# Attention of an audio tower: the last count and the mask on VectorE instead of GpSimd

### What does this kernel compute?

```python
def _L0_attn_ref(x, w_qkv, w_proj, b_proj):
    HEADS, TOPK = 12, 100
    ...
    attn = jnp.einsum('bhnd,bhmd->bhnm', q, k) * SCALE
    kth = jax.lax.top_k(attn, TOPK)[0][..., -1:]
    attn = jnp.where(attn >= kth, attn, -jnp.inf)
    attn = jax.nn.softmax(attn, axis=-1)
    out = jnp.einsum('bhnm,bhmd->bhnd', attn, v)
    ...
```

### What does the change do?

GpSimd's `a_above` goes away with its tiles and semaphores. VectorE compares each of a unit's eight tiles with its threshold itself, with an accumulator that gives the number above, two tiles at a time between the wide operations of the second slot. The starting operations of the youngest unit, which stood there, move to the third slot beside those of the rank.

```diff
@@ GpSimd
                 pool.wait_ge(qk_set, n + 1)
-                ge(pool, halfsum_set, n - 4)
                 ge(pool, s_ps, UH * (n - 1))
...
-            def a_above(u):
-                ...
-                pool.wait_ge(step_set, n + 3)
-                ge(pool, p_set, UH * (n - 1))
-                ge(pool, halfsum_set, n)
-                carry()
-                for t in range(UT):
-                    ins = pool.tensor_scalar(mk[:, m, t, :], s_sb[:, ub, t, 0:N],
-                                             thr[:, (m + 4) % 2, 3, t:t + 1], None, ALU.is_ge)
-                ins.then_inc(mk_set, 1)
-                pool.wait_ge(mk_set, n + 1)
-                ge(pool, bad_set, n)
-                pool.tensor_tensor(halfsum, mk[:, m, :, 0:N // 2], mk[:, m, :, N // 2:N],
-                                   ALU.add).then_inc(halfsum_set, 1)
             def a_period(b, g, p):
-                if unit(b, g, p, 4):
-                    a_above(unit(b, g, p, 4))
@@ VectorE
-                def number():
-                    dv.wait_ge(halfsum_set, n + 1)
-                    carry(6)
-                    short.mark(dv.tensor_reduce(above, halfsum, AX.X, ALU.add))
+                def numbers(two):
+                    if two == 0:
+                        dv.wait_ge(step_set, n + 3)
+                        carry(6)
+                    for t in (2 * two, 2 * two + 1):
+                        short.mark(dv.tensor_scalar(mk[:, m, t, :], s_sb[:, ub, t, 0:N],
+                                                    thr[:, (m + 4) % 2, 3, t:t + 1], None, ALU.is_ge, ALU.add,
+                                                    accum_out=above[:, t:t + 1]))
...
-                return number, ranks, squares, farthest, outside
+                return [lambda two=two: numbers(two) for two in range(4)], (ranks, squares, farthest, outside)
@@ a_period on VectorE
-                rank_of = a_rank(last) if last else idle
+                count, (ranks, squares, farthest, outside) = a_rank(last) if last else (idle, idle[:4])
...
-                a_top(old, 1, start)
-                a_top(old, 2, rank_of)
+                a_top(old, 1, (count[0], count[1], count[2], count[3], ranks))
+                maxima, distance, guess, bounds, started = start
+                ...   # squares_and_maxima: squares() and maxima(); the next two likewise
+                a_top(old, 2, (squares_and_maxima, farthest_and_distance, outside_and_guess, bounds, started))
```

More of the change, by code:

```diff
@@ L237, in build @@
         above = own([P, UT], late)
-        halfsum = own([P, UT * N // 4], late).bitcast(mybir.dt.bfloat16).rearrange("p (t n) -> p t n", t=UT)
         way = own([P, UT], late)
@@ L341, in build @@
         qz_set, pads_set = sem("qz_set"), sem("pads_set")
-        mk_set, halfsum_set = sem("mk_set"), sem("halfsum_set")
         gelu_set = sem("gelu_set")
@@ L444, in _ @@
             a_pad(unit(0, 0, 0, 0))
-            def carry():
-                pool.tensor_tensor(carrier[0:1, 3:4], carrier[0:1, 2:3], carrier[0:1, 2:3], ALU.add)
-            def a_above(u):
[L452 to L455, removed]
-                pool.wait_ge(step_set, n + 3)
-                ge(pool, p_set, UH * (n - 1))
-                ge(pool, halfsum_set, n)
-                carry()
-                for t in range(UT):
-                    ins = pool.tensor_scalar(mk[:, m, t, :], s_sb[:, ub, t, 0:N],
-                                             thr[:, (m + 4) % 2, 3, t:t + 1], None, ALU.is_ge)
-                ins.then_inc(mk_set, 1)
-                pool.wait_ge(mk_set, n + 1)
-                ge(pool, bad_set, n)
-                pool.tensor_tensor(halfsum, mk[:, m, :, 0:N // 2], mk[:, m, :, N // 2:N],
-                                   ALU.add).then_inc(halfsum_set, 1)
             def a_period(b, g, p):
-                if unit(b, g, p, 4):
-                    a_above(unit(b, g, p, 4))
                 if unit(b, g, p, -1):
@@ L1429, in a_period, with squares_and_maxima, farthest_and_distance, outside_and_guess @@
                     divide(0, b - 2, bank[5], pv_ps, 12 * (b - 1))
-                a_top(old, 1, start)
-                a_top(old, 2, rank_of)
+                a_top(old, 1, (count[0], count[1], count[2], count[3], ranks))
+                maxima, distance, guess, bounds, started = start
+                def squares_and_maxima():
+                    squares()
+                    maxima()
+                def farthest_and_distance():
+                    farthest()
+                    distance()
+                def outside_and_guess():
+                    outside()
+                    guess()
+                a_top(old, 2, (squares_and_maxima, farthest_and_distance, outside_and_guess, bounds, started))
                 if g == 0 and has(b + 1):
```

### Where does the old version spend its time?

The page is one execution under the profiler, slowest core; times in us unless marked ns, Lnnn a source line. Parts: engine busy times, 40 slices in busy tenths (PEclk is TensorE's granted clock), DMA queues, the critical chain, the costliest instruction groups (busy, mean ns, idle before and its releaser), DMA issues. The chain is left out here.

```text
span 2834.0 us, 41038 instructions
## 1 busy us (share of the span) xinstructions
PE 2251.7 (79%) x11650; PEld 1893.4 (67%) x11650; DVE 1809.2 (64%) x6540; ACT 1347.3 (48%) x3978; POOL 742.2 (26%) x929
## 2 busy tenths in 40 slices
PE   7656676666666666666469999999999899999999
PEld 3446565556556555655457777777888678888888
DVE  3378888888888878898756666664444333433333
ACT  1587687776767767777322232321111122222222
POOL 0144344343444534443402212210000011111110
PEclk9877676776767666776559999999999899999999
DMA  4000000000000000000020000000000000000000
GB/s 107 1 1 1 2 1 1 1 1 1 1 1 1 1 1 1 1 1 1 1 68 1 1 0 0 0 1 1 0 0 0 1 4 7 6 6 6 6 6 9
DMA packets 8941, 17.45 MB, mean 6 GB/s; under 512 B 1910, under 2 KB 7772, under 8 KB 8284
## 3 DMA queue, kind: packets, MB, share of 16 engines
q1 hardware_dynamic: 5920, 12.28, 1.6%
q10 hardware_dynamic: 2848, 3.46, 0.4%
HBM read 12.27 MB, written 3.07 MB: 5 GB/s over the span
## 5 line engine op out<-in xcount | busy, mean ns | idle before, releaser
L967 ACT ACTIVATE late<-arena,late 125x250 bf16<-125x250 f32 x1152 | 562.9, 498 | 133.6 <-DVE late L1282 133.6
L624 PE MATMUL bank<-w_ident,late 125*125 125x125 f32 x768 | 200.6, 406 | 388.2 <-DVE late L1389 387.5
L624 PEld LDWEIGHTS bank<-w_ident,late 125*125 125x125 f32 x768 | 153.9, 281 | 407.4 <-DVE late L1389 404.9
L1511 DVE TENSOR_TENSOR pair<-pair,arena 128x500 f32<-128x500 f32 x192 | 172.7, 905 | 354.8 <-PE bank L758 297.8
L461 POOL TENSOR_SCALAR pair<-arena,late 125x250 bf16<-125x250 f32 x384 | 370.1, 978 | 0.0
L638 PEld LDWEIGHTS bank<-vaug,late 125*125 125x125 f32 x1536 | 265.1, 251 | 99.4 <-ACT late L977 85.1
L604 PE MATMUL bank<-late 128*125 128x251 f32 x768 | 296.5, 529 | 21.5 <-POOL late L441 18.1
L638 PE MATMUL bank<-vaug,late 125*125 125x17 f32 x1536 | 253.6, 302 | 58.1 <-ACT late L977 58.0
L758 PE MATMUL bank<-late,pair 128*125 128x192 f32 x1536 | 274.8, 332 | 0.0
L758 PEld LDWEIGHTS bank<-late,pair 128*125 128x125 f32 x1536 | 246.6, 187 | 30.5 <-issue 21.9
L1062 ACT ACTIVATE pair<-bank 128x500 f32<-128x500 f32 x192 | 104.0, 585 | 293.6 <-PE bank L736 282.4
(11 more groups left out here) (173 smaller groups left out, 4786.1 us busy)
## 6 DMA issues: line engine op xcount, KB each, us to landing
out_h<-osb ACTq DMA_DIRECT2D x16, 187.5 KB
late<-in_d SPq DMA_DIRECT2D x1, 2304.0 KB, 13.6
arena<-in_frames SPq DMA_DIRECT2D x1, 1562.5 KB
late<-in_d SPq DMA_DIRECT2D x1, 1536.0 KB, 6.6
w_b_d<-in_b_d SPq DMA_DIRECT2D x1, 1152.0 KB
w_a_qk<-in_a_qk SPq DMA_DIRECT2D x1, 768.0 KB
w_b_g<-in_b_g SPq DMA_DIRECT2D x1, 768.0 KB
w_b_u<-in_b_u SPq DMA_DIRECT2D x1, 768.0 KB
```

The lines of the kernel that those rows point to most:

```text
L624: ins = pe.transpose(bank[4][0:P, kh * N + half * P:kh * N + half * P + P], p_sb[:, s % 2, half, kh * P:kh * P + P], ident[0:P, 0:P])
L967: ins = sc.activation(junk[:, t, :], s_sb[:, ub, t, 0:N], ACT.Sign, bias=thr[:, (n_par(u) + k + 1) % 2, k, t:t + 1], scale=-1.0, accum_out ...
L1511: dv.tensor_tensor(hid[:, s % 2, :, :], gl[:, s % 2, :, :], c, ALU.mult).then_inc(hid_set[1], 1)
```

### What were the times without the change?

| what | value |
|---|---|
| median of 3 runs | 2838.53 us (2834.61 to 2839.3) |
| the profiled execution's own time, its span | 2835.78 us, 2834.0 us |
| TensorE busy | 2251.7 us (79%) |
| VectorE busy | 1809.2 us (64%), 6540 instructions |
| ScalarE busy | 1347.3 us (48%) |
| GpSimd busy | 742.2 us (26%) |
| in the stretch of 200 to 1300 us (first attention) | VectorE 941.36 of 1100 us, ScalarE 817.53, TensorE 734.33, GpSimd 476.25 |

### Did it help?

Run time stayed within half a per cent, up by 0.46%.

| | before | after |
|---|---|---|
| median, 7 runs each | 2836.77 us (2833.12 to 2839.3) | 2849.7 us (2845.98 to 2851.97) |
| span of the profiled execution | 2834.0 us | 2847.9 us |
| VectorE busy, 200 to 1300 us | 941.36 us | 963.85 us |
| GpSimd busy, 200 to 1300 us | 476.25 us | 65.98 us |

The changed kernel takes 1.0046 of the time before, interval 1.0034 to 1.0057: 0.5% slower. The second stage begins with the same reciprocal at 1449.81 us before and 1462.69 us after, 12.9 us later, out of 13.9 us by which the two profiled spans differ: the loss arises in the first attention. TensorE's granted clock, 0.71 before and 0.69 after from 200 to 1300 us, hardly moved.

A forecast was written before the change was run, and what follows sets the result against it. VectorE was taken to pace the first attention; -3.5 + 3.3 + 0.5 = +0.3 us per unit over 48 units, about +12 us, gave 2850 us, between 2798 and 2882, with chance 0.50 for slower.

The forecast's parts named there:

- The gains: VectorE, first attention: reduce, wait for GpSimd's halves and slowing beside GpSimd removed, 3.5 us per unit.
- The reduce: VectorE, end of each unit's count: the reduce of GpSimd's half sums goes, 1.19 us per unit.
- The wait before it: VectorE's idle time until GpSimd's halves are added goes, 1.58 us per unit.
- The slowing: VectorE's two-input products and second-slot mask operation run slowly beside GpSimd; most of this goes, 0.75 us per unit.
- The cost of the comparisons: VectorE: eight added comparisons with an accumulator at about 0.41 us each, 3.3 us per unit.
- The rival: VectorE's comparisons run at two elements per cycle, 0.28 us each, 2.2 in all; faster by over 0.2% had chance 0.36.
- The flag wait: VectorE's wait for the flag, 0.84 us, grows by about 0.5 us per unit.
- the step that called the wait a cost of moving the start: Start in third slot delays ScalarE's first count, then copy, TensorE's product and flag; about 0.5 us more flag wait.
- its own strongest rival: Comparisons at two elements per cycle, flag no later: -1.3 us per unit, 2776 us; with the flag later 2800 us.

### Why was the prediction right?

**The main cause.** VectorE sets the pace of this stage, and before a unit's first slot it waits for the flag, a check value that it sends through TensorE and reads back. That wait grew from 37.7 to 77.3 us over the 48 units, and this turned a gain into a loss of 12.9 us. The rest of the change was a gain: with the flag's small TensorE product moved ahead in TensorE's queue, which removes the wait in both kernels, the same change made the kernel 22.8 us faster (2790.67 to 2767.91 us). That much is shown by runs. Why the wait grew is read from traces.

**The gains, forecast 3.5 us per unit.** The forecast took away three things: VectorE's reduce of GpSimd's half sums, the wait for them, and the slowing of VectorE's two-input operations beside GpSimd. The reduce gave 1.11 us start to start (forecast 1.19, its duration). The wait before it was 83.6 / 48 = 1.74 us over all units (forecast 1.58, from a stretch without the start of the stage). The slowing gave 44.8 / 48 = 0.93 us (forecast 0.75). Together 3.8 us. That GpSimd's work was the reason for the slowing was shown by putting it back with its result unread: the 125x250 products went from 472 to 575 ns and the time rose by 103 us, 2.1 us per unit. That is more than 0.93, since in the kernel before some 61 of the 95 us of GpSimd's two-input sums fell into time in which VectorE was idle, mostly waiting for them. The Trainium skill, SBUF — State Buffer, section "Who interferes with whom", says that a VectorE instruction with two SBUF inputs contends with a GpSimd instruction that reads SBUF, and that the later one fully blocks. Beside GpSimd's sum the trace agrees, a 16-element product took 1.89 us beside 1.86 us of GpSimd. Beside GpSimd's comparisons, which read SBUF too, it agrees in part: the mask operation was stalled there by up to 0.3 us, but 16-element products took their usual 0.22 us in the kernel before (a row is in the last section), and the measurement decides.

**The cost of the comparisons, forecast 3.3 us.** It was 3.13 us: 0.39 us each between starts, with the accumulator read, where the forecast had 0.41. The rival, comparisons at twice the rate and 0.28 us each, did not happen. Doing each comparison twice took 3000.5 us in one run, 145 us more and 0.38 us each, so nothing of them fell into a wait. The same page of the Trainium skill, same section, excludes the form of tensor_scalar that writes out its accumulator from the 2-port modes; no run here makes this comparison without it.

**The flag wait, forecast +0.5 us.** It grew by 0.82 us, from 0.79 to 1.61 us per unit. The forecast gave as reason that the start (the first operations on the youngest unit, among them a maximum of 2.2 us), moved from the second slot of a period to the third, delays ScalarE's first count, with the copy, TensorE's product and the flag behind it. That delay is in the trace (the count waited 1.75 us for the start), but it is only about half of the growth, and the step that called the wait a cost of moving the start failed: with the start back in the second slot the wait was 2.7 us and the kernel 1.0194 of the time before. What the forecast left out is that the chain to the flag begins with the last product of the second slot, and that VectorE's third and fourth slots have to be as long to hide it. Over all units the chain took 12.1 us before and 12.5 us after, 0.4 us more; the two slots took 11.2 us before, with the wait for GpSimd and the reduce in them, and 10.8 us after, 0.4 us less. With the start back both shrank, the chain to 11.1 us and the slots to 8.3 us. So part of the wait and the reduce that the change removed had covered the chain to the flag; the start, moved to where they had stood, filled most of that room and kept the loss down.

**The sum.** Forecast -3.5 + 3.3 + 0.5 = +0.3 us per unit; by the traces -3.8 + 3.13 + 0.82 = +0.2, and the measured 12.9 us are 0.27. The three errors, 0.3, 0.2 and 0.3 us, nearly cancel, so that the forecast 2850 us came so close to the measured 2849.7 us is in part luck. The forecast gave "slower" no more than 0.50, and its range began at 2798 us, above the 2776 us of its own strongest rival; a forecast that took that rival in would have had a wider range.

### What carries over to other kernels?

A wait that a change removes may be the cover of a longer chain that ends at the next wait: measure that chain from where it starts against the work that runs beside it, before counting the gain. When work moves onto the pacing engine, keep its slots balanced against the chains that start in them; here moving one unit's starting operations, some 2.5 us of VectorE's time, by a slot was worth 42 us. And look at what stands ahead of a tiny result in an in-order queue: moving one product of one column up in TensorE's queue was worth 81 us in the changed kernel (1.0046 to 0.976 of the time before), six times the change itself.

### What did the runs show of the hardware?

- A VectorE operation with two inputs of 16 elements took 1.89 us, the length of the two-input GpSimd operation beside it (1.86 us), against 0.22 us otherwise. The length of the stall is GpSimd's, so a tiny operation can lose as much as a large one.
- GpSimd's one-input comparisons, 0.9 us each, stalled VectorE less, and not always: the mask operation of 125x500 took up to 962 ns in the kernel before against a median of 670, but the 94 products of 16 elements that began inside such a comparison took 223 ns on average, the others 225. One of them, beside two comparisons of which the first ends at 850.48:

```profile
849.58 2.04 POOL L461 TENSOR_SCALAR pair<-arena,late 125x250 bf16<-125x250 f32 x2
849.98 0.22 DVE L1380 SCALAR_TENSOR_TENSOR late<-w_iota,late 125x16 f32<-125x16 f32 x1
```

- VectorE's comparisons with an accumulator took 463 ns beside GpSimd's work and 465 ns without it, its 125x2000 maximum 2226 and 2230 ns: these one-input operations were not slowed. Two others were: the 125x8 operations that work out the ranks, one input and no accumulator, took 289 and 245 ns on average beside GpSimd's work, 167 and 164 without it.
- GpSimd's copies of 32x250 remain in the changed kernel, with 390 ns each. None of the 384 products there ran at the same time as a copy, so their 472 ns say nothing of copies. An operation with two inputs of 8 elements did meet them and took up to 528 ns against a median of 171; here one of 0.41 us beside a copy, and one of 0.17 us alone:

```profile
832.02 0.41 DVE L1181 SCALAR_TENSOR_TENSOR late<-arena,late 125x8 f32<-125x8 f32 x1
832.03 1.69 POOL L438 COPY late<-late 32x250 f32<-32x250 f32 x4
...
864.92 0.17 DVE L1181 SCALAR_TENSOR_TENSOR late<-arena,late 125x8 f32<-125x8 f32 x1
```
